# A four-stage transformer block in one kernel: the mixture's combination stage replaced by accumulating transfers, its penalty moved to GpSimd, distances placed by identity products

## What was changed

What it does, part by part:

- **No combination.** x1 and x2 become one tensor in memory, in the order (step, sequence), with 128 spare rows in front. The shared expert's result times the gate is added to x1's rows by DVE (`add_shared`), in four buffers that SP loads and stores. Rows that go to the experts are 260 wide: the four extra columns carry the token's row number, its first expert and its two weights, times the gate. For each expert tile DVE makes a factor per row (`factors`), ACT's copy of the result scales by it, and POOL adds the rows into x2 with an accumulating indirect transfer (`add_rows`), which waits for the one before.
- **Penalty on GpSimd.** POOL loads `h_all` and computes the pairs; DVE has only the end of it. The scatter needs the weights, so it waits for the whole routing (`sent_ready` 3). ACT's root of the penalty goes from step 30 to 16, the exponential from 34 to 24, and the weight loads to steps 1 to 8. The gate's tanh is computed at the start of the GRU.
- **Distances.** The statistics of x2 become part of it; rows come by ACT's queue, ACT squares the context, POOL adds the two halves, and one product with ones stands for two. All distances stay in `dist` and are put in place by 364 products with the identity, 16 at a time per bank (the last 12), which ACT and DVE copy into `table`.

```diff
-            for t in range(TT):
-                store_shared(t)
+            def load_x1(t):
+                sp.dma_start(y_s[t % SHARED_ROWS], x2[P * (t + 1):P * (t + 2), :]).then_inc(x1_in[t % SHARED_ROWS], 16)
...
+            for t in range(TT):
                 sp.wait_ge(sy_ready, t + 1)
+                sp.dma_start(x2[P * (t + 1):P * (t + 2), :], y_s[t % SHARED_ROWS]).then_inc(sy_stored[t % SHARED_ROWS], 16)
+                if t + SHARED_ROWS < TT:
+                    sp.wait_ge(sy_stored[t % SHARED_ROWS], 16 * (t // SHARED_ROWS) + 16)
+                    load_x1(t + SHARED_ROWS)
...
             def turn_of(n, u):
                 sp.wait_ge(x_turned, n + 1)
+                sp.wait_ge(factor_ready, n + 1)
                 load(n + 2, u)
-                store(n - 1, 1 - u)
...
+            for j in range(STEPS):
+                pool.dma_start(h_all[32 * j:32 * j + 32, :, 0:DIM], h_view[j]).then_inc(h_in, 16)
...
+            chain.together(*[g.tensor_tensor(p, raw, inv[:, :, 0:n], ALU.mult) for s, n, p, raw in pairs])
+            chain.together(*[g.tensor_tensor(p, p, inv[:, :, s:EXPERTS], ALU.mult) for s, n, p, raw in pairs])
+            chain.together(*[g.tensor_tensor(p, p, p, ALU.mult) for s, n, p, raw in pairs])
...
             pool.wait_ge(h_in, 16 * STEPS)
-            pool.wait_ge(slots_ready, 2)
+            pool.wait_ge(sent_ready, 3)
...
+            def add_rows(n, u):
+                pool.wait_ge(y_ready, n + 1)
+                at_least(pool, added, 16 * n)
+                nc.gpsimd.indirect_dma_start(x2, bass.IndirectOffsetOnAxis(ap=number[u][:, 0:1], axis=0),
+                                             y[u], None, compute_op=ALU.add).then_inc(added, 16)
...
+                if i == 16:
+                    act.wait_ge(pairs_ready, 1)
+                    act.wait_ge(chosen_ready, 1)
+                    nc.scalar.activation(en[:], row2[:], ACT.Sqrt).then_inc(root_out, 1)
...
             def take_y(n, u, first):
                 act.wait_ge(y_done, n + 1)
+                act.wait_ge(factor_ready, n + 1)
                 if not first:
-                    act.wait_ge(y_stored[u], 8 * (n - u))
-                nc.scalar.copy(y[u], ps_y[:, 0:DIM]).then_inc(y_ready, 1)
+                    act.wait_ge(added, 16 * (n - 1))
+                nc.scalar.activation(y[u], ps_y[:, 0:DIM], ACT.Copy, scale=factor[u][:, 0:1]).then_inc(y_ready, 1)
...
+            def factors(n, u, first=False):
+                dve.wait_ge(xs_in[u], 8 * (n - u) + 16)
+                if not first:
+                    dve.wait_ge(y_ready, n - 1)
+                    dve.wait_ge(added, 16 * (n - 1))
...
+            def distance(b):
+                pe.wait_ge(added, b + 1)
+                at_least(pe, square_ready, b - RING + 1)
+                nc.tensor.matmul(ps_d[b % RING][0:S, 0:KV], ones[:, 0:S], both[b % RING][:], start=True, stop=False).then_inc(ones_done, 1)
...
+                for n in range(slots(g)):
+                    for r in range(BANDS):
+                        at = n * DSTEPS + SKEW * r
+                        done = nc.tensor.matmul(ps_x[g % RING][band(r), at:at + S], dist[:, :, BAND * r + SLOTS * g + n], ident[0:S, 0:S],
+                                                start=True, stop=True)
+                done.then_inc(placed, 1)
```

More of the change, by code:

```diff
@@ L1109, in _ @@
                 silu(i)
-                if f == 2 and c > 0:
-                    for t in range(2 * (c - 1), 2 * c):
-                        take_shared(t)
                 if i in LOADS:
@@ L1243, in routing_steps @@
             yield
[L1244 removed]
+            chain.step(v.tensor_scalar(base[:], base[:], float(P), -1.0, ALU.mult, ALU.add))
             yield
@@ L1350, in _ @@
                 product_shared(i)
+                if i % FC == 2 and i > FC:
+                    for t in range(2 * (i // FC - 1), 2 * (i // FC)):
+                        add_shared(t)
                 if i == 0:
@@ L1365, in _ @@
                 if i >= 9:
-                    for _ in range(3 if i <= 21 else 2):
+                    for _ in range(3):
                         next(route, None)
+            for t in range(2 * (CHUNKS - 1), TT):
+                add_shared(t)
             for _ in route:
@@ L1604, in distances @@
[L1604 to L1607 removed]
+        dist = sb("all", [S, B, WIDE])
+        c_in = [sb(f"ctx{u}", [P, KT, KVP]) for u in range(CTX)]
+        square = [sb(f"square{u}", [P, KT, KV]) for u in range(RING)]
+        both = [sb(f"both{u}", [P, KV]) for u in range(RING)]
@@ L1639, in _ @@
-            turn_of(0)
-            nc.gpsimd.memset(table[:, 0:SKEW * (BANDS - 1), :], FAR).then_inc(cleared, 1)
-            nc.gpsimd.memset(table[:, S:DSTEPS, :], FAR).then_inc(cleared, 1)
-            nc.gpsimd.memset(table[:, SKEW * (BANDS - 1):S, LAST_BAND:BAND], FAR).then_inc(cleared, 1)
-            with pool.Fori(1, B // AT_ONCE) as i:
-                turn_of(i)
+            nc.gpsimd.memset(dist[:, :, KV:WIDE], FAR).then_inc(padded, 1)
+            for b in range(B):
+                pool.wait_ge(squared, b + 1)
+                at_least(pool, ones_done, b - RING + 1)
+                nc.gpsimd.tensor_tensor(both[b % RING][:], square[b % RING][:, 0, :], square[b % RING][:, 1, :], ALU.add).then_inc(added, 1)
@@ new lines, in stats_of @@
+            def stats_of(g):
+                some = slice(GROUP * g, GROUP * g + GROUP)
+                dve.wait_ge(rows_in[g], 16)
+                for b in range(GROUP * g, GROUP * g + GROUP):
+                    v.bn_stats(stats[:, b, :], rows[:, b, :]).then_inc(stats_done, 1)
+                for b in range(GROUP * g, GROUP * g + GROUP):
+                    dve.wait_ge(stats_done, b + 1)
+                    v.bn_aggr(mean_var[:, b, :], stats[:, b, :]).then_inc(aggregated, 1)
+                dve.wait_ge(aggregated, GROUP * g + GROUP)
+                v.tensor_scalar(rstd[:, some], mean_var[:, some, 1], LN_EPS, None, ALU.add).then_inc(root_in, 1)
@@ new lines, in _ @@
+            for b in range(B + LEAD):
+                if b < B:
+                    turn(b)
+                if b >= LEAD:
+                    distance(b - LEAD)
+            pe.wait_ge(far_set, 2 * RING)
+            pe.wait_ge(padded, 1)
+            pe.wait_ge(dist_ready, B)
+            for g in range(PLACES):
+                if g >= RING:
+                    pe.wait_ge(taken[g % 2], (g - RING) // 2 + 1)
+                for n in range(slots(g)):
[4 more added lines that the diff above has]
+                done.then_inc(placed, 1)
```

546 lines of the change are left out of this document (267 added, 279 removed).

## The computation

```python
x = x + tanh(g_xattn[0]) * attention(layernorm(x), ctx)
x = x + tanh(g_ffn[0])  * mixture(layernorm(x))
x = x + tanh(g_xattn[1]) * align(ctx, layernorm(x))
x = x + tanh(g_ffn[1])  * capacity_experts(layernorm(x))

# mixture: a GRU over the 100 steps gives 8 routing vectors of 128 per token
gram = einsum('bsed,bsfd->bsef', routing, routing)
diff_n = l2norm(gram - eye(8));  penalty = mean(sum(diff_n ** 2))
scores = (1 - cosine(expr, routing)) * (1 + penalty)
top_v, top_i = top_k(scores, 2);  mult = softmax(top_v)
out = sum over the two chosen experts e of  mult_e * mlp_e(xf)
return out + shared_mlp(xf)

# align: for each sequence, with a = ctx rows (361) and b = layernorm(x) rows (100)
D = sqrt(max(|a|^2 + |b|^2 - 2 a.b, 0))      # 361 x 100
# then a time warping table over D, its backtrack, and a sum of ctx rows per token
```

## Baseline

| | |
|---|---|
| median of 3 runs | 3774.8 us (3770.7 to 3775.59) |
| profiled execution, its own time | 3779.32 us |
| span of its profile | 3777.5 us |
| granted TensorE clock, mean | 0.905 of full speed |
| PE busy | 3025.9 us, 80% of the span |
| DVE busy | 1433.4 us, 38% |
| ACT busy | 939.0 us, 25% |
| POOL busy | 712.2 us, 19% |

### One profiled run, no edit

One profiled execution on the slowest core, in us unless ns is written; L12 is line 12 of the kernel. 1 busy time (PEld: TensorE's weight loads), 2 busy tenths in 40 slices (PEclk: granted clock), 3 DMA queues, 4 the chain that ended last, 5 costly groups with the idle time before them and its releaser, 6 DMA issues. The chain is left out here.

```text
span 3777.5 us, 72553 instructions
## 1 busy us (share of the span) xinstructions
PE 3025.9 (80%) x27072; PEld 1682.3 (45%) x27073; DVE 1433.4 (38%) x3149; ACT 939.0 (25%) x2544; POOL 712.2 (19%) x695
## 2 busy tenths in 40 slices
PE   5999999849999999999999996599993370053992
PEld 3666666624444444434444344465552130043661
DVE  4666666542322232222322233212223337972011
ACT  2555555521111111111111111122220026422110
POOL 1111111101222222222222221500004230003003
PEclk9999999969999999999999998799997695575996
DMA  5111111030000000000000005311115693022222
GB/s 206 43 34 34 43 34 34 28 111 16 22 21 17 21 18 20 21 17 21 22 16 21 17 21 150 117 32 43 42 43 150 122 115 74 0 64 82 95 107 78
DMA packets 119771, 205.38 MB, mean 54 GB/s; under 512 B 28048, under 2 KB 89136, under 8 KB 114960
## 3 DMA queue, kind: packets, MB, share of 16 engines
q1 hardware_dynamic: 97168, 136.88, 14.1%
q0 software_dynamic: 16576, 49.59, 3.9%
q10 hardware_dynamic: 5824, 15.86, 1.2%
HBM read 136.82 MB, written 60.82 MB: 52 GB/s over the span
## 5 line engine op out<-in xcount | busy, mean ns | idle before, releaser
L905 PE MATMUL gru_ps_rz<-whh,h_all 128*32 128x512 f32 x6400 | 707.4, 594 | 0.0
L677 POOL TENSOR_TENSOR h_all<-h_all 128x1024 f32<-128x1024 f32 (+3 forms) x246 | 367.4, 1518 | 820.0 <-DVE stat L691 695.1
L905 PEld LDWEIGHTS gru_ps_rz<-whh,h_all 128*32 128x32 f32 x6400 | 197.7, 110 | 452.0 <-issue 452.0
L910 PE MATMUL gru_ps_n<-whh,h_all 128*32 128x256 f32 x6400 | 363.7, 379 | 0.0
L837 DVE TENSOR_TENSOR h_all<-h_all,gru_state 128x256 f32<-128x256 f32 x100 | 48.4, 484 | 661.1 <-ACT h_all L866 661.1
L526 PE MATMUL att_turned<-ident,att_probs 100*121 100x100 f32 x1536 | 272.4, 287 | 31.0 <-ACT att_probs L359 25.1
L910 PEld LDWEIGHTS gru_ps_n<-whh,h_all 128*32 128x32 f32 x6400 | 208.0, 110 | 180.0 <-issue 59.8
L526 PEld LDWEIGHTS att_turned<-ident,att_probs 100*121 100x121 f32 x1536 | 212.8, 185 | 164.6 <-issue 131.1
L430 DVE TENSOR_REDUCE att_neg_max<-att_score 100x1 f32<-100x361 f32 x512 | 248.2, 526 | 58.0 <-PE att_score L518 58.0
L359 ACT ACTIVATE att_probs<-att_score,att_neg_max 100x361 f32<-100x361 f32 x512 | 261.3, 569 | 9.8 <-DVE att_neg_max L430 9.8
L866 ACT ACTIVATE h_all<-gru_ps_rz 128x512 f32<-128x512 f32 x100 | 59.7, 597 | 720.3 <-PE gru_ps_rz L905 720.3
(11 more groups left out here) (304 smaller groups left out, 4238.7 us busy)
## 6 DMA issues: line engine op xcount, KB each, us to landing
cap_w<-in_w SPq DMA_DIRECT2D x16, 1024.0 KB
states<-gru_state SPq DMA_DIRECT2D x100, 128.0 KB
h_all<-states SPq DMA_DIRECT2D x25, 512.0 KB, 3.6
whh<-in_whhT POOLq DMA_DIRECT2D x8, 1536.0 KB, 17.6
att_c_in<-in_ctxT SPq DMA_DIRECT2D x32, 363.0 KB, 3.0
dist_d_ctx<-in_ctxT SPq DMA_DIRECT2D x32, 363.0 KB, 10.2
align_ctx<-in_ctx_rows SPq DMA_DIRECT2D x32, 363.0 KB
moe_out<-mix_room SPq DMA_DIRECT2D x82, 128.0 KB
```

The source lines that it names most:

```text
L677: done = nc.gpsimd.tensor_tensor(last.prod[:, row:row + rows, :], a, b, ALU.mult)
L905: last = nc.tensor.matmul(ps_rz[quarter(q), :], stateT[c % 2][:, quarter(c // 2)], rz_columns(whh, c, q), start=False, stop=(c == GC - 1))
L910: last = nc.tensor.matmul(ps_n[quarter(q), 0:GQ], stateT[c % 2][:, quarter(c // 2)], n_columns(whh, c, q), start=(c == 0), stop=(c == GC - 1))
```

## A guess before measuring

It saw a different limit per stage: stalls, TensorE, the combination's gathers and DVE steps, small DMA pieces. Gains 73 + 67 + 12 = 152 off 3779.3 give 3627, less 4.5 is 3623, stated as 3624 us; range 3568 to 3710.

## Timing with the edit

Change in run time: -4.2%.

The changed kernel takes 3616.85 us (median of 4 runs, 3605.81 to 3618.66), the kernel before 3773.52 us beside it (4 runs, 3770.70 to 3775.59): a ratio of 0.9583 [0.9568, 0.9597]. The forecast was 3624 us, range 3568 to 3710. The profiled execution has a span of 3616.9 us, 160.6 less than before.

What follows compares the result with a forecast made beforehand.

Steps and rivals of the forecast that it cites:

- The adds are hidden: Expert tiles: 57 serial adds of 3.5 to 5.6 us stay under the 6.18 us tile, costing 0.
- Rival A: Expert tiles: adds above 6.18 us set the pace; 7% for slower than before, 8% for a pace between 6.2 and 8.8.
- The combination: Between last y copy and x2 load: 80 us become 7, a gain of 73 (72 to 74).
- the stage's end: After the last add, before the distances: some 2.5 us, part of the 7 us left of the combination.
- Distances: From x2's load to align: 185.5 us become 118, a gain of 67 (+81 to -32).
- Placement with its end: End of the distances: 728 records taken as 30 us (16 to 41), plus 2 for last copy and end.
- Rival C: Distances: placement runs serially, 129 us for 30, giving 3723 us, or 3670 at the middle; 15%.
- rival D: Distances stay bound by the DMA engines, 15 MB at 106 GB/s, 142 us instead of 78, giving 3690; 5%.
- The shared phase: Shared expert beside routing: 210 us become 194, a gain of 16, less 4 for row transfers: 12 (-10 to +55).
- The rule on the port pair: Shared phase: DVE and POOL take turns on a shared port pair, some 5 us less gain, held in the range.
- The scatter stall returns whole: Shared phase: TensorE's stall during the 50 scatters stays whole, 40 us, as all scatters are kept.
- Rival B: Shared phase: the scatter stall goes because it came from what ran beside it, giving 3584 us; 20%.

Runs made afterwards that it cites:

- six_rows: gaps with six buffers instead of four for rows of x1, and the wait for the last add on SP instead of POOL; 3570.5 us, ratio 0.9475.
- double_add: The changed kernel with each accumulating transfer given out twice, the second after the first has landed; 3749.8 us, one run.
- gaps: The changed kernel with POOL waiting for the landing after every 8 scatters; 3578.7 us, ratio 0.9482.
- penalty_dve: gaps with the penalty's pair sums back on DVE, and the ACT and TensorE steps that need them four later; 3587.0 us, ratio 0.9520.
- one_scatter: The changed kernel with only the first of the 50 scatters; 3560.6 us, one run.
- plain_pool: The changed kernel with the 50 scatters as plain transfers of the same 128 rows to consecutive places, unbroken on POOL; 3573.2 us, one run.
- half_rows: The changed kernel with 64 instead of 128 rows in each of the 50 scatters, unbroken; 3625.5 us, one run.

## Review

### Why the prediction was right, step by step

**The adds are hidden: right.** The latency L of an add was taken as 4.5 us (3.5 to 5.6). Doubling the adds gives 4.25, and the last two of the change are given out at 2856.26 and 2860.58, the second behind the landing of the first: 4.3. The tiles kept their pace, 346.1 us for 56. Rival A leaned on a rule: the Trainium skill ("DMA: Bandwidth & Descriptors", "Rules for kernel authors") has an accumulate read its destination and write it later, so the next on the same bytes must wait. The trace shows the price of that wait, 4.25 us for each add. That leaving out the wait loses sums, no run here shows.

**The combination: 66.5 for 73.** From the end of the last y copy (2859.38) to the next stage pass 13.4 us where the sum had 7, and the sign "5 to 9 us after the last y copy" did not come. Until the last add is given out 1.2 us pass, because it waits for the one before; the sum had no term for this. The add itself takes 4.3. The rest, 7.9 us, is the stage's end, "some 2.5" us in the sum, read from the kernel before: this is the term that was mis-sized. What makes it long stays open. The next stage's first row names L2312 as what released it, the block in which POOL clears the semaphores, and that block stood at this place in the kernel before too. In six_rows, where POOL waits for nothing any more after its last issue, POOL still takes 8.31 us from that to its next operation, which points to POOL. But in double_add, whose POOL waits for the last landing as in the change, the next stage begins 7.7 us after the last add is given out, so some 3.5 us after its landing:

```profile
2996.99 1.55 POOL L1131 DMA_INDIRECT x<-mix_room,mix_number  x1 [2.46 <-DMA x<-mix_room,mix_number]
3004.72 0.18 POOL L1623 MEMSET dist_all<- 100x96 f32 x1 [6.17 <-POOLq L2315]
```

**Distances: 83.8 for 67.** From the first load to TensorE's first transpose pass 9.2 us (8.5 in the sum). The loop runs from 2881.99 to 2953.38, 71.4 us, where the sum had 72 for its pace, 2.5 for the clock and 3 to drain: the pace was right, and the 5.5 us beside it were already in it. Placement with its end takes 21.0 us where the sum had 30 + 2; this is the term that was mis-sized most. The groups by line:

```profile
L1759 PE MATMUL dist_ps_x<-ident,dist_all 100*32 100x100 f32 x728 | 17.2, 251 | 4.4 <-issue 3.1 <-ACT dist_all L1645 1.3
L1607 ACT COPY table<-dist_ps_x 128x424 f32<-128x424 f32 (+1 forms) x12 | 7.0, 584 | 13.9 <-PE dist_ps_x L1759 13.9
```

728 records of 100 columns in 17.2 us of busy time are 24 ns each: the reading "by its columns" (22 ns, 16 us) of the earlier trace rows is right, and 57 ns is no floor. Rival C (serial, 129 us) is out by the same row, and rival D (the DMA engines stay the bound) by the DMA share of 0.49.

**The shared phase: 16.1 for 12, by a different way.** In the stretch before the first scatter TensorE now gets 72.96 of 86.9 us done (2297.3 to 2384.2), where it had 61.08 of 88.5 before (2292.4 to 2380.9): the stall of 22.8 us did go, and 12 us of work stand earlier. But at ACT's root, the step that the sum priced at 7 us for a wait for POOL's pairs, it was DVE that came last:

```profile
2357.27 1.28 ACT L1166 ACT_TABLE_LOAD   x1 [11.56 <-DVE mix_chosen L1261]
2353.37 0.48 DVE L1373 SCALAR_TENSOR_TENSOR mix_room<-mix_ps_m,gate_ffn,mix_room 128x256 f32<-128x256 f32 x1 [10.21 <-DMA mix_room<-x]
2328.85 1.10 SPq L1051 DMA_DIRECT2D x<-mix_room  x1
2341.47 0.33 SPq L1045 DMA_DIRECT2D mix_room<-x  x1
```

POOL was through at 2349.4 (2351 in the prediction); its four loads of `h_all` took 3.1 us to give out, not 11.8. By itself it would have held ACT, which was free at 2345.7, for 3.7 us. What came late was DVE, which waited 10.21 us for a row tile of x1, the sixth. SP gave out its load at 2341.47, so it took 11.9 us to land. And SP gave it out only then because the load waits for the store of the same buffer, given out at 2328.85, 12.6 us before. The sum had 2 x 2.1 us for store and load together. The DMA engines were full: their share is 1.02 from 2312 to 2352. Of the 15.65 MB that moved from 2312 to 2360, 11.58 are the experts' weights in ACT's queue, whose loads the change puts at steps 1 to 8 (before, two of the eight came at steps 18 and 22); their medians from issue to landing are 13.3 and 15.5 us. The prediction left this traffic out, and the wait that it led to, "DVE waiting for x1 rows in the shared phase", is one of its own signs of being wrong. Six buffers take the wait away and bring the first scatter 9.3 us forward; there ACT's root does wait for POOL at the last, 0.39 us. The first scatter, forecast for 2374, came at 2384.22 for that reason and because the GRU ended 4.8 us later; in six_rows it came at 2373.91. That the phase still gained 4 us more than forecast is therefore not to the credit of the sum.

The rule on the port pair (the Trainium skill, "SBUF — State Buffer", "Who interferes with whom") was held in the range with 5 us. It shows, but small: DVE's L1252 takes 0.58 us at 2340.37 beside a pair product of POOL, and 0.36 at 2355.30 without one. With the pairs on POOL (gaps) and on DVE (penalty_dve) DVE is through its wait for x1 51.6 us behind the mark, so up to there the lock cost nothing on the path.

**The scatter stall returns whole: right,** though I could name no mechanism. The prediction prices it at 40 us in its text and carries 43 in its sum; against one_scatter, plain_pool and gaps the changed kernel loses 56, 44 and 38 us. Rival B (20%) was that it came from what runs beside it; one_scatter, plain_pool and half_rows leave that in place and show that the hole goes with the indirect transfers.

That the sum comes so near is partly luck, because errors offset each other. The kernel gained 16.8 us more than forecast in the distances and 4.1 more in the shared phase; it lost 6.5 at the seam, 4.8 at the GRU's end and 0.9 behind align. The profiled execution (3618.66) is 8 us under the 3627 of the sum.

### What to carry to other kernels

Before replacing a stage by transfers under another, double the transfer: the pace per tile gives its serial latency, and here it was free because that (4.25 us) stays under the tile (6.18 us). Where one engine gives out dozens of indirect transfers in a row, look at what the other engines get done meanwhile, and break the row: here one pause of 1.5 to 1.9 us after every 8 was worth 38 us, after every 12 or 16 much less. A reload that waits for its buffer's store is priced by the traffic of that moment, here 12.6 and 11.9 us, not by the 2.1 us of a quiet one; two more buffers brought the first scatter 9.3 us forward, and with the stage's last wait on an idle queue the kernel came out 8 us shorter (3 by the ratios, within their intervals).

### What was not expected of the hardware

- An unbroken row of indirect transfers on POOL stops TensorE, ACT and DVE 13 to 17 transfers in. In the change's hole single matmuls come every 2.1 to 2.8 us and wait for nothing that the trace records ("issue"):

```profile
2428.21 0.58 PE L1450 MATMUL mix_ps_g<-hT,shared_w 128*128 128x256 f32 x1 [2.21 <-issue]
2430.31 0.59 PE L1450 MATMUL mix_ps_u<-hT,shared_w 128*128 128x256 f32 x1 [1.52 <-issue]
2433.11 0.59 PE L1450 MATMUL mix_ps_u<-hT,shared_w 128*128 128x256 f32 x1 [2.21 <-issue]
```

  Through what the engines are held up stays open; no run here tells it. It is not the landing, which takes as long after 16 as after 8, not the bytes, and not full DMA engines (a share of 0.26).
- The end of the stage with the accumulating transfers, with the clearing of semaphores behind it, takes 7.9 us from the last landing to the next stage in the change and some 3.5 in double_add. Why it differs, no run here tells.
- An accumulating transfer of 128 rows of 1 KB takes POOL 1.55 us to give out, a plain scatter of 128 rows 0.97.
